# 64-wide attention: the probabilities are turned by VectorE in 32x32 blocks and put in place by SP's transfers, GpSimd normalises, the output is summed pair by pair

### What is the reference?

```python
qh = (q @ w_q + b_q).reshape(B, Sq, 16, 64).transpose(0, 2, 1, 3)
kh = (k @ w_k + b_k).reshape(B, Sk, 16, 64).transpose(0, 2, 1, 3)
vh = (v @ w_v + b_v).reshape(B, Sk, 16, 64).transpose(0, 2, 1, 3)
attn = softmax(einsum('bhqd,bhkd->bhqk', qh / 8, kh), axis=-1)
out = einsum('bhqk,bhkd->bhqd', attn, vh).transpose(0, 2, 1, 3).reshape(B, Sq, 1024)
out = out @ w_o + b_o
out = (out - mean(out)) * rsqrt(var(out) + 1e-6) * ln_g + ln_b
```

### What does the change do?

TensorE's transposes and ScalarE's copies are taken out. GpSimd multiplies the exponentials by the reciprocal sums. VectorE turns a tile of both heads (128x1024) in one transpose, which turns each 32x32 block in place of the block grid, and SP moves the blocks to their partitions: 16 transfers for each two tiles, each of 32 partitions times 4 runs of 512 bytes (64 KB), from one of two block buffers into one of two pair buffers. The values are multiplied two pairs later, not one. The output projection is done pair by pair into its own PSUM banks, which a matmul with zeros opens, and the queue of ten finished pairs shrinks to two. The slots of the projections move.

```diff
...
         p = c.sb(ctx, tag + "probs", [P, 3, 2, S], F32)
-        pT = c.sb(ctx, tag + "probs_T", [P, 2, 2, TB, S], F32)
-        oT = c.sb(ctx, tag + "o_T", [P, OR, S], F32)
+        blocks = c.sb(ctx, tag + "probs_blocks", [P, 2, KB, 128], F32)
+        pT = c.sb(ctx, tag + "probs_T", [P, 2, TB, 2, QB, 128], F32)
+        oT = c.sb(ctx, tag + "o_T", [P, 2, S], F32)
+        zero = c.sb(ctx, tag + "zero", [P, 1], BF16)
...
         s = c.ps(ctx, tag + "scores", [P, 2, 2, 512], F32)
-        tp = c.ps(ctx, tag + "probs_tp", [P, 2, TB, P], F32)
+        out = c.ps(ctx, tag + "out_acc", [P, TB, D], F32)
...
+        moved = [[c.sem(f"{tag}p_moved{i}{half}") for half in range(2)] for i in range(2)]
+        zero_set = c.sem(tag + "zero_set")
+        MOVES = QB * QB
...
+        def wait_moved(eng, k):
+
+            g, half = divmod(k, 2)
+            eng.wait_ge(moved[g % 2][half], 16 * MOVES * (g // 2 + 1))
+
+        def block_rows(i, k, kb):
+
+            return blocks[QB * 8 * i:QB * 8 * (i + 1), k % 2, kb::QB, :]
+
+        def turned_rows(i, k, kb):
+
+            g, half = divmod(k, 2)
+            return pT[QB * 8 * kb:QB * 8 * (kb + 1), g % 2, :, half, i, :]
+
+        def wait_turned(eng, k):
+            g = k // 2
+            eng.wait_ge(turned, 2 * k + 2)
+            wait_pos(eng, w_done, g - 1)
...
+                def put_out(g, t):
+                    b, m = divmod(g, HP)
+                    if t == 0:
+                        pe.wait_ge(oT_copied, g + 1)
+                    if m == 0 and t % 2 == 0:
+                        wait_pos(pe, out_read, (b - 1) * TB + t + 2 if b else 0)
+                        nc.tensor.matmul(out[:, t:t + 2, :].rearrange("p t d -> p (t d)"), c.identb[:], zero[:].to_broadcast([P, 2 * D]),
+                                         start=True, stop=False)
+                    last = nc.tensor.matmul(out[:, t, :], oT[:, g % 2, t * P:(t + 1) * P], wo[:, m, :],
+                                            start=False, stop=(m == HP - 1 and t % 2 == 1))
+                    if m == HP - 1 and t % 2 == 1:
+                        last.then_inc(out_done, 1)
...
-                def turn(n):
-                    pe.wait_ge(sc_done, n + 1)
-
-                    wait_pos(pe, copied, 2 * n)
-                    for h in range(2):
-                        for kt in range(TB):
-                            last = nc.tensor.transpose(tp[:, h, kt, :], p[:, n % 3, h, kt * P:(kt + 1) * P], c.ident[:])
-                    last.then_inc(turned, 1)
-
                 def weigh(g, kt):
                     if kt == 0:
-                        pe.wait_ge(copied, 2 * TB * (g + 1))
-                        wait_values(pe, 8 * (g // HP + 1))
+                        wait_moved(pe, 2 * g)
+                        wait_moved(pe, 2 * g + 1)
+                        wait_values(pe, HP * (g // HP + 1))
 
                         wait_pos(pe, oT_copied, g)
                     v = vs[g // HP % 2]
+                    turned_p = pT[:, g % 2, kt, :, :, :].rearrange("p s i (t h b) -> p (s i t) h b", t=2, h=2)
                     for h in range(2):
                         at = (g % HP * 2 + h) * dk
-                        last = nc.tensor.matmul(op[h * dk:(h + 1) * dk, :], v[:, kt, at:at + dk], pT[:, g % 2, h, kt, :],
+                        last = nc.tensor.matmul(op[h * dk:(h + 1) * dk, :], v[:, kt, at:at + dk], turned_p[:, :, h, :],
                                                 start=(kt == 0), stop=(kt == TB - 1))
                     if kt == TB - 1:
                         last.then_inc(w_done, 1)
...
-                for n in range(U + TB):
+                pe.wait_ge(zero_set, 1)
+                for n in range(U + 2 * TB):
                     g, t = divmod(n, TB)
                     if n + 2 < U:
                         scores(n + 2)
...
+                    if g >= 2:
+                        if t == 0:
+                            for kt in range(TB - 1):
+                                weigh(g - 2, kt)
+                        elif t == 1:
+                            weigh(g - 2, TB - 1)
+                        else:
+                            put_out(g - 2, 2 * t - 4)
+                            put_out(g - 2, 2 * t - 3)
+                    if t == 1 and value_at(g) is not None:
+                        pe.wait_ge(q_ready, min(g + 2, G))
+                        values(value_at(g), aux[:])
+                    if t == 2 and key_at(g) is not None:
+                        wait_values(pe, min(HP + g - 1, B * HP))
+                        project(wk, c.ctxT, g + 2, aux[:], k_done)
                     if t == 3 and g + 2 < G:
-                        wait_key(pe, g + 1)
-                        wait_values(pe, nv)
-                        wait_pos(pe, out_read, nout)
+                        if key_at(g) is not None:
...
-                    if n < U:
-                        turn(n)
-                    if g >= 1:
-                        weigh(g - 1, t)
...
+            @block.sync
+            def _(sp):
+                for k in range(2 * G):
+                    wait_turned(sp, k)
+                    for i in range(QB):
+                        for kb in range(QB):
+                            sp.dma_start(turned_rows(i, k, kb), block_rows(i, k, kb)
+                                         ).then_inc(moved[k // 2 % 2][k % 2], 16)
 
...
+                for n in range(U):
+                    pool.wait_ge(rd_done, n + 1)
+                    pool.wait_ge(e_done, 2 * n + 2)
+                    for h in range(2):
+                        last = nc.gpsimd.tensor_scalar(p[:, n % 3, h, :], p[:, n % 3, h, :], rden[:, n % 4, h:h + 1],
+                                                       None, ALU.mult)
+                    last.then_inc(sc_done, 1)
...
-
-                def copies(n):
-                    g, t = divmod(n, TB)
-                    act.wait_ge(turned, n + 1)
-
-                    if t == 0:
-                        wait_pos(act, w_done, g - 1)
-                    for h in range(2):
-                        nc.scalar.copy(pT[:, g % 2, h, :, t * P:(t + 1) * P], tp[:, h, :, :]).then_inc(copied, 1)
...
-                def share(n):
-                    dve.wait_ge(rd_done, n + 1)
-                    for h in range(2):
-                        last = nc.vector.tensor_scalar(p[:, n % 3, h, :], p[:, n % 3, h, :], rden[:, n % 4, h:h + 1],
-                                                       None, ALU.mult)
-                    last.then_inc(sc_done, 1)
+                def turn(n):
+                    k, t = divmod(n, 2)
+                    dve.wait_ge(sc_done, n + 1)
+                    if t == 0 and k >= 2:
+                        wait_moved(dve, k - 2)
+                    to = blocks[:, k % 2, :, t * 64:(t + 1) * 64].rearrange("p j (h b) -> p h j b", h=2)
+                    nc.vector.transpose(to, p[:, n % 3, :, :].rearrange("p h (j a) -> p h j a", a=32)).then_inc(turned, 1)
...
                 def keep(g):
                     dve.wait_ge(w_done, g + 1)
-
-                    if g >= OR:
-                        dve.wait_ge(out_done, TB * ((g - OR) // HP + 1))
-                    nc.vector.tensor_copy(oT[:, g % OR, :], op[:]).then_inc(oT_copied, 1)
+                    nc.vector.tensor_copy(oT[:, g % 2, :].rearrange("p (s t i b) -> p s i t b", s=2, t=2, i=QB),
+                                          op[:].rearrange("p (s i t b) -> p s i t b", s=2, t=2, i=QB)).then_inc(oT_copied, 1)
...
                 dve.wait_ge(later_loaded, 64)
-                for n in range(U):
+                for n in range(U + 2 * TB):
                     g, t = divmod(n, TB)
-                    if t == 0 and g >= 2:
-                        keep(g - 2)
                     if n + 1 < U:
                         inverse(n + 1)
+                    if t == 2 and value_at(g) is not None:
+                        values(value_at(g), aux)
                     if n + 2 < U:
                         maxima(n + 2)
-                    if n + 1 < U:
-                        share(n + 1)
-                    j = values_at(g, t)
-                    if j is not None:
-                        values(j, aux)
-                    j = out_at(g, t)
-                    if j is not None:
-                        out_tile(j, aux[:, 0:D])
+                    if n < U:
+                        turn(n)
+                    if t == 1 and g >= 2:
+                        keep(g - 2)
+                    b, r = divmod(n - 2 * TB, HP * TB)
+                    if b >= 1 and r < TB:
+                        out_tile((b - 1) * TB + r, out[:, r, :])
...
```

More of the change, by code:

```diff
@@ L46, in __init__ @@
         self.stats = self.sb(ctx, "x_stats", [P, NT, 6], F32)
-        self.ones_row = self.sb(ctx, "ones_row", [1, S], F32)
         self.ones_pp = self.sb(ctx, "ones_square", [P, P], BF16)
@@ L104, in constants @@
     def constants(dve):
-        nc.vector.memset(c.ones_row[:], 1.0)
```

(93 more changed lines are left out.)

### What did one profiled run look like?

How to read it: one execution, slowest core, us unless ns; L and a number is a source line. 1 busy time by engine, 2 the same in 40 slices (tenths; PEclk the granted TensorE clock), 3 DMA queues, 4 the chain that set the end, 5 groups by cost and what they waited for, 6 DMA issues and landing times. The chain is left out here.

```text
span 3127.7 us, 43429 instructions
## 1 busy us (share of the span) xinstructions
PE 2719.3 (87%) x14726; PEld 1524.9 (49%) x14820; DVE 1875.5 (60%) x4748; ACT 1724.2 (55%) x2884; POOL 856.1 (27%) x958
## 2 busy tenths in 40 slices
PE   7899879959999999677699989999858888888887
PEld 4233349924444444333322247999624444444453
DVE  6777651155556565422688740111579999999963
ACT  3566521136555555211177732333169999999963
POOL 4101020030000000021300022000458888888840
PEclk9899989989999999888899999999979999999998
DMA  5211146620000000498212254999330010100001
GB/s 166 59 49 57 46 173 217 220 63 1 1 1 1 1 1 1 193 423 360 79 48 69 58 195 183 344 344 346 103 125 11 21 28 21 28 14 19 25 27 47
DMA packets 161834, 325.85 MB, mean 104 GB/s; under 512 B 29392, under 2 KB 128464, under 8 KB 138448
## 3 DMA queue, kind: packets, MB, share of 16 engines
q1 hardware_dynamic: 146384, 297.90, 27.3%
q0 software_dynamic: 4608, 12.59, 1.3%
q10 hardware_dynamic: 10624, 12.58, 1.2%
HBM read 273.71 MB, written 49.15 MB: 103 GB/s over the span
## 5 line engine op out<-in xcount | busy, mean ns | idle before, releaser
L3236 DVE TENSOR_TENSOR_SCAN L3x_behind<-L3x_first_exp,L3x_beside_scan 128x513 f32<-128x513 f32 x256 | 309.4, 1209 | 0.0
L3116 POOL TENSOR_TENSOR L3x_fade<-L3x_behind,L3x_apart 128x1024 f32<-128x1024 f32 x128 | 280.4, 2191 | 71.0 <-DVE L3x_behind L3236 47.5
L1370 ACT ACTIVATE L1x_probs<-L1x_scores,L1x_neg_max 128x512 f32<-128x512 f32 x256 | 173.7, 684 | 217.3 <-DVE L1x_neg_max L1422 217.3
L1422 DVE TENSOR_REDUCE L1x_neg_max<-L1x_scores 128x2 f32<-128x1024 f32 x128 | 156.5, 1224 | 142.2 <-PE L1x_scores L1270 142.2
L3154 ACT ACTIVATE L3x_first_exp<-L3x_scores,L3x_nm 128x512 f32<-128x512 f32 x256 | 229.6, 897 | 9.8 <-DVE L3x_nm L3228 9.7
L3182 ACT ACTIVATE L3x_probs_T<-L3x_probs_tp 128x512 f32<-128x512 f32 x256 | 205.5, 803 | 13.2 <-PE L3x_probs_tp L3044 13.2
L815 DVE CUSTOM_DVE_ANT_0 L0x_masked_scores<-L0x_s,L0x_mask_q 128x512 f32<-128x512 f32 x256 | 167.0, 685 | 61.5 <-issue 54.5
L3162 ACT ACTIVATE L3x_fade<-L3x_fade,L3x_rl 128x512 f32<-128x512 f32 x256 | 199.5, 948 | 0.0
L1702 ACT ACTIVATE L2f_hiddenT<-L2f_hidden_ps,L2f_b1s 128x128 f32<-128x128 f32 x312 | 97.7, 364 | 184.4 <-PE L2f_hidden_ps L1637 184.3
L810 DVE TENSOR_REDUCE L2x_neg_max<-L2x_s 128x1 f32<-128x512 f32 x256 | 164.6, 686 | 39.4 <-PE L2x_s L706 39.0
L3228 DVE TENSOR_REDUCE L3x_nm<-L3x_scores 128x1 f32<-128x512 f32 x256 | 172.9, 675 | 18.6 <-remote 17.3
(11 more groups left out here) (549 smaller groups left out, 6192.1 us busy)
## 6 DMA issues: line engine op xcount, KB each, us to landing
L2f_w1s<-in_L_w SPq DMA_DIRECT2D x39, 1024.0 KB, 7.8
L2f_w2s<-in_L_w SPq DMA_DIRECT2D x39, 1024.0 KB, 6.4
L1f_w1s<-in_L_w SPq DMA_DIRECT2D x32, 1024.0 KB, 18.2
L1f_w2s<-in_L_w SPq DMA_DIRECT2D x32, 1024.0 KB, 13.1
L0f_w1s<-in_L_w SPq DMA_DIRECT2D x16, 1024.0 KB, 6.2
L0f_w2s<-in_L_w SPq DMA_DIRECT2D x16, 1024.0 KB, 5.3
L0x_q_stack<-L0x_q_parts SPq DMA_DIRECT2D x96, 64.0 KB, 2.6
L0x_k_stack<-L0x_k_parts SPq DMA_DIRECT2D x96, 64.0 KB, 2.6
```

Source lines behind the costliest of these rows:

```text
L1370: nc.scalar.activation(p[:, n % 3, h, :], s[:, n % 2, h, :], ACT.Exp, bias=nmax[:, n % 4, h:h + 1], accum_out=den[:, n % 4, h:h + 1]).then ...
L3116: nc.gpsimd.tensor_tensor(fz[:, f:f + 2, :], bs[:, fb:fb + 2, 0:S], w, ALU.mult).then_inc(y_done, 1)
L3236: nc.vector.tensor_tensor_scan(bs[:, f, :], ex[:, t, :], beside[:, 0:1].to_broadcast([P, S + 1]), 0.0, ALU.add, ALU.bypass).then_inc(f_don ...
```

### How long did it take before?

| What | Value |
|---|---|
| span of the profiled execution | 3127.7 us |
| measured, median of three | 3135.51 us |
| TensorE matmul busy, whole span | 2719.3 us (87%) |
| VectorE, ScalarE, GpSimd busy, whole span | 1875.5, 1724.2, 856.1 us |
| the attention stage: first scores to the last product of the output projection | about 672 to 1280 us of the span |
| the multiply of GpSimd by a scalar in a later layer (line 3107), 128x1024 f32 | 2782 ns mean |
| a 64 KB transfer that SP issues in the first layer (L0x_q_stack) | 2.6 us median, issue to landing |
| a 384 KB transfer that SP issues there (L0x_q_parts) | 3.1 us median, issue to landing |

### What happened to the run time?

Slower: a run takes 2.8% more time than it did.

The changed kernel takes 3222.06 us (median of four runs, 3219.44 to 3224.22) against 3135.59 us for the kernel before: ratio 1.0284, 95% interval 1.0269 to 1.0298. The prediction was 3070 us and faster.

A forecast was written before the change was run, and what follows sets the result against it. TensorE was taken to bound the attention stage at 18.6 us a pair; without transposes 16.2 was expected. 32 pairs times 2.4 us saves 77 us, less 12 at the end: 65 us, about 3070 us, between 3025 and 3130 (8 in 10).

The forecast's parts named there:

- TensorE is the limit before, and taking the transposes off it makes room: Attention stage: TensorE busy 149.23 of 150 us; removing transposes, 1.04 us a tile, leaves about 14.5 us a pair.
- SP issues one transfer every 0.47 us, so 32 transfers a pair make 15.0 us: SP's queue in the attention stage: at 0.47 us an issue, a pair's 32 moves take 15.0 us, close to limiting.
- three limits: Attention stage, per pair: TensorE's work 14.5 us, SP's issues 15.0, the loop of maxima and exponentials some 14.5.
- The strongest way to the other side: SP's moves of 128 runs of 512 bytes cost 0.60 us, 19.2 us a pair; kernel about 3165 us; slower 0.11.
- 16.2 us a pair for all three limits together: Attention stage: limits of 14.5 to 15 us and uneven TensorE slots give 16.2 us a pair, from 18.6, saving 77 us.
- The last pair waits for its moves, 12 us more at the end: End of the attention stage: the last pair's products wait about 10 us for transfers; 12 us taken off the saving.
- GpSimd's multiply is hidden and VectorE's transpose costs as much as the maxima: Attention stage, per tile: GpSimd's multiply about 2.8 us, hidden; VectorE's transpose about 1.2 us, beside the exponentials.

### Why was the prediction wrong?

The main cause of the slower time is the pace at which SP can issue the moves. An issue takes 0.60 us in the median, and the 1024 of them start 0.66 us apart in the mean; 32 a pair make 21.1 us, and a pair took 20.8 us after the change and 18.3 us before. Between the first move and the last SP had no wait. With a quarter of the issues given to ScalarE's queue, the same bytes moved and the kernel took 3072.68 us instead of 3222.06; with three quarters of the moves left out it took 3040.31 us. The kernel before took 3135.59 us.

- *TensorE is the limit before, and taking the transposes off it makes room.* Right. They were 123.0 us of TensorE's time in 550 us of the stage before. With three quarters of the moves left out a pair takes 15.5 us and TensorE, busy 146.99 of 150 us, is the limit once more (14.5 us of work were forecast).
- *SP issues one transfer every 0.47 us, so 32 transfers a pair make 15.0 us.* This is the step that failed: the price of an issue. The 0.47 us was read from transfers of the same 64 KB that come from DRAM, in another layer. The moves run from SBUF to SBUF, and in a group by themselves, with nothing else running, they took 0.60 us to issue where the same shape from DRAM took 0.43. That 0.17 us, 32 times a pair and 32 pairs, is 174 us of SP's time. The forecast had three limits between 14.5 and 15.0 us a pair; in the run the queue alone set the pace. Whether it is the two ends that make the price stays open, since a group of another shape from DRAM (16 partitions, runs of 1024 bytes) took 0.594 us.
- *The strongest way to the other side: a move costs 0.60 us, a pair 19.2 us, the kernel 3165 us.* The right way and too small: the issue itself is 0.60 us, but the next one starts 0.64 to 0.66 us after it. With the measured 20.8 us a pair the same sum (32 times 2.2 us over the 18.6 us it reckoned with, and 12 us at the end) gives 3218 us. The 0.60 us was a guess that no row gave; that an issue takes just that long is luck. The prediction looked for the cost in the runs of 512 bytes. It isn't there: runs of 256 bytes took the same 0.60 us, and transfers of 256 KB in runs of 512 bytes moved 323 GB/s from the same queue, against 100 in the stage. The Trainium skill, "DMA: Bandwidth & Descriptors", section "Why small descriptors are slow (HBM only)", says that transfers between SBUF and SBUF don't pay the penalty of small descriptors. The runs agree to within a tenth: at the same busy time of the DMA engines runs of 256 bytes move nearly as much as runs of 512 (51 GB/s at a share of 0.21, 95 at 0.37).
- *16.2 us a pair for all three limits together.* As an estimate of what lies behind SP's issues it was 0.7 us too high: 15.5 us with three quarters of the moves left out. That a pair took 16.3 us with a quarter of the issues on ScalarE's queue is no proof of it: SP waited only 8.1 us between 700 and 1200 us there (4.6 for VectorE's blocks, 3.5 for TensorE's products), while TensorE was busy 142.21 of 150 us. Which of the two held that pace isn't shown.
- *The last pair waits for its moves, 12 us more at the end.* The number came near, 10.5 us from the last exponentials to the next layer, but in part by luck. The products of the last pair began 19.4 us later than before, counted from the last exponentials, as SP's last move began only 24.4 us after these. The output projection of the last pair alone, 1.99 us where that of eight pairs in one go took 14.08, then shortened the rest by 8.9 us, which the prediction had not counted.
- *GpSimd's multiply is hidden and VectorE's transpose costs as much as the maxima.* Right in effect: GpSimd took 2 x 1.56 us a tile where 2.8 were forecast, and the transpose 1.24 us where 1.2 were. GpSimd still stood 246.7 of 600 us waiting for work.

Added up as the prediction adds, pairs and end, the measured sizes give the outcome: 32 pairs times 2.5 us more (20.8 - 18.3) are 80 us, and 10.5 us at the end make 91 us, of 94.7 us between the two profiled spans. The long waits of VectorE (237.7 us for landed moves) and of ScalarE (333.7 us for maxima, which stand behind those transposes in VectorE's program order) are how SP's pace reaches every engine, not a second cause: with a quarter of the issues on ScalarE's queue and the same two block buffers VectorE's wait fell to 60.9 us in 500.

### What carries over to other kernels?

A transfer has a price on the queue that issues it. Within SBUF that price went by the number of transfers, hardly by their bytes: count the transfers of a period, multiply by the time from one start to the next, measured on a transfer with the same two ends (SBUF or DRAM) and the same shape, and set that beside the period. A row of a transfer of the same size but other ends isn't good enough when the result lies near the limit. If the queue is the limit while the data have room, a second queue helps, as it did here. Fewer and larger transfers should help as well (8 runs a transfer cost 0.62 us to issue where 4 cost 0.60), but no run put that into the kernel.

### What did the runs show of the hardware?

- Issue times on SP, each the median of 16: within SBUF 0.60 us for 32 partitions x 4 runs x 512 bytes, 0.60 for 256 bytes, 0.60 for 2 runs, 0.62 for 8 runs, 0.59 for one run of 2048 bytes, 0.67 for 128 partitions x 4 x 512. From or to DRAM 0.43 us for 32 x 4 x 512, but 0.594 us for 16 x 4 x 1024 from DRAM, although the transfers of 16 partitions and 64 KB from DRAM in the first layer take 0.43. What decides between the two prices stays open; that bytes and runs hardly matter is shown within SBUF alone. ScalarE's queue took 0.625 us in the median for the move of the change.
- TensorE's granted clock fell from 1.00 to a mean of 0.88 (720 to 1320 us) while the moves held it up, with waits of up to 7.7 us for what VectorE delivered, so the engine ran part of the stage at 1.2 GHz. With a quarter of the moves issued by ScalarE the mean was 0.98 in the stretch where it was busy 142 of 150 us. The Trainium skill, "TensorE: Matmul & The Clock Gate", section "HAM oscillation — how this bites in real kernels", tells of a kernel whose matmuls wait for transfers and start over at the lower clock each time. This trace agrees, by its 0.88. That the slower matmuls cost time here is shown by nothing: TensorE was busy only 480 of the 600 us, and SP, which set the pace, waited for none of them.
